# Scores of batches 1 to 3 from halves stacked on 96 rows, and the gate bias once a batch

**Profiler page.** The page is one execution under the profiler, slowest core; times in us unless marked ns, Lnnn a source line. Parts: engine busy times, 40 slices in busy tenths (PEclk is TensorE's granted clock), DMA queues, the critical chain, the costliest instruction groups (busy, mean ns, idle before and its releaser), DMA issues.

```text
span 233.7 us, 4257 instructions
## 1 busy us (share of the span) xinstructions
PE 216.4 (93%) x1160; PEld 117.4 (50%) x1160; DVE 180.3 (77%) x466; ACT 155.0 (66%) x311; POOL 158.2 (68%) x211
## 2 busy tenths in 40 slices
PE   6759889999999989799999899999999999999983
PEld 2514566867787655344544344444444444444431
DVE  4567988977897756799885989976889876768771
ACT  2348476886786669576779676676666766776661
POOL 1678997998776417888653877666685665555561
PEclk9999999999998899999999999999999999999998
DMA  5896000000000257752055567045467063466301
GB/s 176 288 420 247 4 0 1 1 3 0 0 4 0 68 137 169 179 146 39 11 164 126 126 127 181 1 141 134 126 151 205 31 169 93 105 180 158 112 3 45
DMA packets 12361, 24.94 MB, mean 107 GB/s; under 512 B 1234, under 2 KB 2228, under 8 KB 12340
## 3 DMA queue, kind: packets, MB, share of 16 engines
q1 hardware_dynamic: 12340, 24.69, 38.1%
HBM read 23.38 MB, written 1.31 MB: 106 GB/s over the span
## 4 chain that ended last, share of the span: by engine, by line
PE 54%; POOL 11%; issue 5%; ACT 2%; DVE 1%; POOLq 0%; DVEq 0%
PE bank L486 15%; PE bank L487 15%; PE bank L488 15%; POOL side_lo L1626 7%; PE bank L596 2%; POOL w_lo L1517 2%; PE bank L556 1%; PE bank L609 1%; PE bank L627 1%; PE bank L728 1%; ACT prob_t L864 1%; PE bank L617 0%; PE bank L581 0%; PE bank L580 0%; POOL rstd L1482 0%
## 5 line engine op out<-in xcount | busy, mean ns | idle before, releaser
L1626 POOL TENSOR_TENSOR side_lo<-prob_t,side_hi 128x512 f16<-128x512 f32 x67 | 77.6, 1159 | 42.0 <-ACT side_hi L993 40.4
L1361 DVE SCALAR_TENSOR_TENSOR bank<-bank,fb,score 128x512 f32<-128x512 f32 x63 | 47.6, 755 | 13.7 <-PE bank L488 12.4
L993 ACT ACTIVATE side_hi<-prob_t 128x512 f16<-128x512 f32 x67 | 42.0, 628 | 24.0 <-DVE prob_t L1370 23.8
L985 ACT ACTIVATE score<-bank,fb 128x512 f32<-128x512 f32 x68 | 46.3, 681 | 14.6 <-PE bank L488 13.7
L486 PE MATMUL bank<-xt_hi,w_hi 128*128 128x512 f16 x136 | 51.6, 379 | 0.0
L487 PE MATMUL bank<-xt_lo,w_hi 128*128 128x512 f16 x136 | 51.5, 379 | 0.0
L488 PE MATMUL bank<-xt_hi,w_lo 128*128 128x512 f16 x136 | 51.5, 379 | 0.0
L1370 DVE TENSOR_TENSOR prob_t<-bank,cw_all 128x512 f32<-128x512 f32 x63 | 43.6, 692 | 6.5
L486 PE MATMUL bank<-side_hi,w_hi 128*128 128x512 f16 (+1 forms) x69 | 26.0, 377 | 3.7 <-POOL side_lo L1626 3.5
L488 PE MATMUL bank<-side_hi,w_lo 128*128 128x512 f16 (+1 forms) x69 | 25.9, 376 | 0.0
L487 PE MATMUL bank<-side_lo,w_hi 128*128 128x512 f16 (+1 forms) x69 | 25.9, 376 | 0.0
(11 more groups left out here) (165 smaller groups left out, 365.8 us busy)
## 6 DMA issues: line engine op xcount, KB each, us to landing
cw_all<-cw_scratch SPq DMA_DIRECT2D x24, 512.0 KB, 6.2
cw_all<-cw_scratch SPq DMA_DIRECT2D x8, 384.0 KB, 5.1
w_raw<-w_in SPq DMA_DIRECT2D x3, 960.0 KB, 10.0
x<-x_in SPq DMA_DIRECT2D x4, 256.0 KB, 8.2
cw_all<-cw_scratch SPq DMA_DIRECT2D x8, 128.0 KB, 2.8
fside<-fside_in SPq DMA_DIRECT2D x1, 768.0 KB, 9.3
y_out<-x SPq DMA_DIRECT2D x3, 256.0 KB, 6.5
att<-att_in SPq DMA_DIRECT2D x1, 512.0 KB, 5.0
```

What stands on the lines that cost most here:

```text
L985: nc.scalar.activation(silu[:, par, :], bank[2 * par][:, :], ACT.Silu, bias=cols(fb, FB_B1 + j, 1)).then_inc(silu_ready, 1)
L993: nc.scalar.activation(h_hi[:, (b + r) % HBUFS, :], h_v[:, (b + r) % 2, :], ACT.Copy).then_inc(h_hi_ready, 1)
L1361: nc.vector.scalar_tensor_tensor(h_u[:, :], h_u[:, :], cols(fb, FB_B3 + j, 1), silu[:, par, :], ALU.add, ALU.mult).then_inc(u_ready, 1)
L1626: nc.gpsimd.tensor_tensor(h_lo[:, at, :], h_v[:, (b + r) % 2, :], h_hi[:, at, :], ALU.subtract)\
```

**Old kernel.**

- median of 3 runs: 234.9 us (233.45 to 235.46)
- the profiled execution: time, span: 235.44 us, 233.7 us
- TensorE busy: 216.4 us, 93%
- VectorE, ScalarE, GpSimd busy: 180.3, 155.0, 158.2 us
- mean granted TensorE clock: 0.988

**Reference program.**

```python
q = split_heads(layernorm(x) @ Wq.T + bq)                 # 16 heads of 8
k = split_heads(ctx @ Wk.T + bk)                          # 32 keys
scores = einsum('bhqd,bhkd->bhqk', q, k) / sqrt(8)
scores = where(mask == 0, -1e9, scores) + attn_bias
probs  = softmax(scores)
...
x = x + tanh(g_xattn) * (out @ Wo.T + bo)
xf = layernorm(x)
weights, indices = top-4 experts of softmax(xf @ gw + gb), by groups
x = x + tanh(g_ffn) * (sum over experts + shared expert)
```

**Change tried.**

- Batch 0 keeps its scores as they were.
- For batches 1 to 3, each group of four heads has 32 rows of queries and 32 rows of keys. DMAs stack them on 96 rows: queries as high, low, high, keys as high, high, low. GpSimd lays the stacked keys apart by head (128 columns a group). One product of 96 rows then makes all three terms of a group, and four such products, each into its own 128 columns, make a tile.
- The queue of SyncE issues 12 DMAs for the keys and 12 for the queries of each batch. TensorE waits for them at a batch's first score.
- VectorE's three and GpSimd's three key layouts of batches 1 to 3 go; GpSimd gets three of the stacked keys, and a clearing at the start. Places of the low halves of queries and of batch 1's scaling move.
- The bias of the gate's logits comes by one product of 128 columns for a batch in place of four of 32 columns, in two batches.
- Eight products of zeros are put before the transposes of batch 1's norm.

```diff
+CROWS = HPC * HD
+STACK = 3 * CROWS
@@ SyncE
+            def stack_keys():
+                sp.wait_ge(k_stack_cleared, 1)
+                sp.wait_ge(k_step, 3)
+                for s, part in enumerate((k_hi, k_hi, k_lo)):
+                    for g in range(CHUNKS):
+                        sp.dma_start(k_stack[s * CROWS:(s + 1) * CROWS, g, :],
+                                     part[g * CROWS:(g + 1) * CROWS, KEYS:BATCHES * KEYS]).then_inc(k_stacked, 16)
+            def stack_queries(b):
+                sp.wait_ge(q_hi_ready, b + 1)
+                if b == 3:
+                    sp.wait_ge(score_psum, 2 * TPB)
+                for s in (0, 2, 1):
+                    if s == 1:
+                        sp.wait_ge(q_lo_ready, b + 1)
+                    part = q_lo if s == 1 else q_hi
+                    for g in range(CHUNKS):
+                        sp.dma_start(q_stack[s * CROWS:(s + 1) * CROWS, b % 2, g, :],
+                                     part[g * CROWS:(g + 1) * CROWS, b % 2, :]).then_inc(q_stacked[b], 16)
+            stack_keys()
+            for b in range(1, BATCHES):
+                stack_queries(b)
@@ TensorE, logits
+                if soon(n):
+                    nc.tensor.matmul(product_bank(n)[:, 0:TE].rearrange("p (t e) -> p t e", t=TPB), bo_pick[:, :],
+                                     bo_rows[:, DIM:DIM + EXPERTS].unsqueeze(1).to_broadcast([2 * KEYS, TPB, EXPERTS]),
+                                     start=True, stop=True)
                 for t in range(TPB):
-                    if soon(n):
-                        nc.tensor.matmul(out, bo_pick[:, :], bo_rows[:, DIM:DIM + EXPERTS], start=True, stop=False)
@@ TensorE, scores
+                elif t.place == 0:
+                    pe.wait_ge(q_stacked[t.batch], 16 * 3 * CHUNKS)
+                    pe.wait_ge(kbd_stacked, t.batch)
...
+                for g in range(CHUNKS):
+                    mm = nc.tensor.matmul(cols(bank[t.par], g), cols(q_stack[:, t.batch % 2, g, :], t.place),
+                                          kbd_stack[0:STACK, t.batch - 1, g, :], start=False, stop=True,
+                                          skip_group_check=True)
+                mm.then_inc(score_psum, 1)
@@ TensorE, step
                 if (c, r) == (FIRST_C, 1):
+                    keep_warm(8, bank[2])
                     norm_transpose(1)
@@ ScalarE
+                if n == 2:
+                    act.wait_ge(score_psum, TPB)
+                if n == 3:
+                    act.wait_ge(q_stacked[1], 16 * 3 * CHUNKS)
+                if (c, r) == (FIRST_C, 3):
+                    query_scale(1)
                 exps(Tile(c, r, 0))
...
-                if (c, r) == (FIRST_C, 3):
-                    query_scale(1)
@@ VectorE
-                if isinstance(c, int) and (c, r) in KEYS_AT:
-                    keys_apart(KEYS_AT[c, r])
@@ GpSimd
+            nc.gpsimd.memset(k_stack[:, :, :], 0.0).then_inc(k_stack_cleared, 1)
+            def keys_stack_apart(b):
+                if b == 1:
+                    pool.wait_ge(k_stacked, 16 * 3 * CHUNKS)
+                    pool.wait_ge(own_ready, 1)
+                keys = k_stack[:, :, (b - 1) * KEYS:b * KEYS]
+                nc.gpsimd.tensor_tensor(
+                    kbd_stack[:, b - 1, :, :].rearrange("p g (h k) -> p g h k", h=HPC),
+                    keys.unsqueeze(2).to_broadcast([P, CHUNKS, HPC, KEYS]),
+                    own_head[:, :].unsqueeze(1).unsqueeze(3).to_broadcast([P, CHUNKS, HPC, KEYS]), ALU.mult)\
+                    .then_inc(kbd_stacked, 1)
-            QUERY_LO_AT = {(0, 0): 1, (0, 3): 2, (1, 2): 3}
+            QUERY_LO_AT = {(-1, 3): 1, (0, 3): 2, (1, 2): 3}
-            KEYS_AT = {(-1, 1): 1, (0, 1): 2, (1, 1): 3}
+            KEYS_AT = {(0, 0): 1, (0, 2): 2, (1, 1): 3}
```

More of the change, by code:

```diff
@@ L103, in program @@
         k_hi, k_lo = sb("k_hi", [P, BATCHES * KEYS], F16), sb("k_lo", [P, BATCHES * KEYS], F16)
-        kbd_hi = sb("kbd_hi", [P, BATCHES * HK], F16)
-        kbd_lo = sb("kbd_lo", [P, BATCHES * HK], F16)
+        kbd_hi = sb("kbd_hi", [P, HK], F16)
+        kbd_lo = sb("kbd_lo", [P, HK], F16)
+        k_stack = sb("k_stack", [P, CHUNKS, (BATCHES - 1) * KEYS], F16)
+        kbd_stack = sb("kbd_stack", [P, BATCHES - 1, CHUNKS, P], F16)
+        q_stack = sb("q_stack", [STACK, 2, CHUNKS, SEQ], F16)
+        own_head = sb("own_head", [P, HPC], F32)
         v_rep = sb("v_rep", [P, BATCHES * DIM], F32)
@@ L122, in program @@
         qf = sb("qf", [P, 2, SEQ], F32)
-        q_hi, q_lo = sb("q_hi", [P, TOKENS], F16), sb("q_lo", [P, TOKENS], F16)
+        q_hi, q_lo = sb("q_hi", [P, 2, SEQ], F16), sb("q_lo", [P, 2, SEQ], F16)
         score = sb("score", [P, TPB, HK], F32)
@@ L196, in program @@
             sem("xn_ready"), sem("xt_psum"), sem("xt_hi_ready"), sem("xt_lo_ready"))
+        k_stack_cleared, k_stacked, own_ready, kbd_stacked = (
+            sem("k_stack_cleared"), sem("k_stacked"), sem("own_ready"), sem("kbd_stacked"))
+        q_stacked = [sem(f"q_stacked{b}") for b in range(BATCHES)]
         q_psum, qf_ready, q_hi_ready, q_lo_ready = (
@@ L533, in logits @@
                     th, tl = cols(xt_hi, b * TPB + t), cols(xt_lo, b * TPB + t)
-                    if soon(n):
-                        nc.tensor.matmul(out, bo_pick[:, :], bo_rows[:, DIM:DIM + EXPERTS], start=True, stop=False)
-                    nc.tensor.matmul(out, th, gw_hi[:, :], start=not soon(n), stop=False)
-                    nc.tensor.matmul(out, th, gw_lo[:, :], start=False, stop=False)
-                    mm = nc.tensor.matmul(out, tl, gw_hi[:, :], start=False, stop=True)
+                    nc.tensor.matmul(out, th, gw_hi[:, :], start=not soon(n), stop=False, skip_group_check=soon(n))
+                    nc.tensor.matmul(out, th, gw_lo[:, :], start=False, stop=False, skip_group_check=soon(n))
+                    mm = nc.tensor.matmul(out, tl, gw_hi[:, :], start=False, stop=True, skip_group_check=soon(n))
                 mm.then_inc(logit_psum, 1)
@@ L569, in scores @@
                     return
[L570 to L574, removed]
+                if t.n == 0:
+                    pe.wait_ge(q_hi_ready, 1)
+                    pe.wait_ge(q_lo_ready, 1)
+                    pe.wait_ge(kbd_hi_ready, 1)
+                    pe.wait_ge(kbd_lo_ready, 1)
+                elif t.place == 0:
+                    pe.wait_ge(q_stacked[t.batch], 16 * 3 * CHUNKS)
+                    pe.wait_ge(kbd_stacked, t.batch)
                 if t.after(2):
@@ L580, in scores @@
                 nc.tensor.matmul(bank[t.par][:, :], ident16[:, :], cols(side_hi, t.place, HK), start=True, stop=False)
-                nc.tensor.matmul(bank[t.par][:, :], ident16[:, :], cols(side_lo, t.place, HK), start=False, stop=False)
-                split_product(bank[t.par][:, :], cols(q_hi, t.n), cols(q_lo, t.n), cols(kbd_hi, t.batch, HK),
-                              cols(kbd_lo, t.batch, HK), start=False).then_inc(score_psum, 1)
+                nc.tensor.matmul(bank[t.par][:, :], ident16[:, :], cols(side_lo, t.place, HK), start=False, stop=t.batch > 0)
+                if t.batch == 0:
+                    split_product(bank[t.par][:, :], cols(q_hi[:, 0, :], t.n), cols(q_lo[:, 0, :], t.n), kbd_hi[:, :],
+                                  kbd_lo[:, :], start=False).then_inc(score_psum, 1)
+                    return
+                for g in range(CHUNKS):
[3 more added lines that the diff above has]
+                mm.then_inc(score_psum, 1)
             def weighted_values(t):
@@ L826, in query_scale @@
                 act.wait_ge(qf_ready, n + 1)
-                nc.scalar.activation(cols(q_hi, n, SEQ), qf[:, n % 2, :], ACT.Copy).then_inc(q_hi_ready, 1)
+                if n == 2:
+                    act.wait_ge(score_psum, TPB)
+                if n == 3:
+                    act.wait_ge(q_stacked[1], 16 * 3 * CHUNKS)
+                nc.scalar.activation(q_hi[:, n % 2, :], qf[:, n % 2, :], ACT.Copy).then_inc(q_hi_ready, 1)
             def bounds(step, lo, hi):
@@ L1111, in keys_apart @@
                 nc.vector.tensor_tensor(
-                    heads(cols(kbd_hi, b, HK)), over_heads(cols(k_hi, b, KEYS)), per_head(a("head_of_row"), KEYS), ALU.mult)\
+                    heads(kbd_hi[:, :]), over_heads(cols(k_hi, b, KEYS)), per_head(a("head_of_row"), KEYS), ALU.mult)\
                     .then_inc(kbd_hi_ready, 1)
@@ L1143, in _ @@
             split_lo(0)
+            nc.vector.tensor_reduce(own_head[:, :], a("head_of_row").rearrange("p (g h) -> p h g", g=CHUNKS), AXX, ALU.add)\
+                .then_inc(own_ready, 1)
             dve.wait_ge(mask_loaded, 16)
@@ L1150, in _ @@
             dve.wait_ge(q_hi_ready, 1)
-            nc.vector.tensor_tensor(cols(q_lo, 0, SEQ), qf[:, 0, :], cols(q_hi, 0, SEQ), ALU.subtract).then_inc(q_lo_ready, 1)
+            nc.vector.tensor_tensor(q_lo[:, 0, :], qf[:, 0, :], q_hi[:, 0, :], ALU.subtract).then_inc(q_lo_ready, 1)
```

(9 more changed lines are left out.)

**Predicted.** The prediction took TensorE to pace the kernel from about 31 to 72 us. Its terms summed as 234.9 - 3.9 (less work) + 2.9 (waits for query DMAs) = 233.9 us, taken as 233.8, range 231.0 to 237.0.

**After the run.** New time over old: 1.033, so slower.

| | before | with the change |
|---|---|---|
| median | 235.18 us, 4 runs (233.45 to 235.51) | 242.45 us, 4 runs (241.22 to 244.30) |
| ratio, 95% interval | | 1.033 (1.024 to 1.043) |
| the profiled execution: time, span | 235.44, 233.7 us | 241.35, 239.6 us |
| mean granted TensorE clock, profiled | 0.988 | 0.964 |
| TensorE busy | 216.4 us | 216.2 us |

What follows compares the result with a forecast made beforehand.

Steps and rivals of the forecast that it cites:

- That TensorE paces attention and its work there is what shrinks: From about 31 to 72 us TensorE paces the kernel; each tile, holding it about 3.8 us, saves 0.21 to 0.43 us.
- the lower of the two bounds given (0.22 to 0.44): Per attention tile, the four small products were forecast to add 0.22 to 0.44 us on TensorE; 0.22 is by columns alone.
- A gain of 4.4 us from less work, 3.9 after wider waits: 12 attention tiles save 2.5 to 5.2 us, gate bias about 0.6; together about 4.4, perhaps 0.5 only widening waits.
- Waits of 2.0 and 0.9 us for twelve DMAs issued one after the other: First scores of batches 1 and 2 come 2.0 and 0.9 us later: issue 5.5 us, landing 1.6; batch 3 has room.
- The clock as an unlikely extra: Fewer columns and two new pauses might drop TensorE's clock to 1.2 GHz: one more 3.8 us tile at half speed.
- the path to slower: Strongest way to a slower kernel: TensorE's clock falls from 2.4 to 1.2 GHz, giving 237.6 us; slower by over 1%: 0.25.
- No change that matters, chance of slower 0.25: Whole kernel: 233.8 us; chances 0.30 faster by over 1%, 0.45 within 1%, 0.25 slower by over 1%.

**Why the prediction was wrong.**

The main cause of the loss is that TensorE waits for the stacked queries at the first score of batches 1 and 2, and that its clock falls around these waits. With the query DMAs and their waits left out (the narrow products then take the high queries as they lie) the kernel took 230.48 us; with them, and the waits filled with products of zeros, through which the clock stayed at 2.4 GHz, 238.48 us; the change as it is, 242.45 us. So some 12.0 us hang on the DMAs, of which 8.0 remain when the clock is kept. The narrow products with all the rest gave 3.7 us against the 234.18 us of before in the same group of runs. (The change ran in the group of the 235.18 us, 7.3 us slower than before there.)

How the 12.0 us split in the change itself is read best from where tiles begin, as the filled waits were 1.8 us longer than the change's own. Up to the first feed-forward product its profiled execution loses 10.6 us to the one without the DMAs: 3.3 us by a later start of batch 1, 2.1 us in the wait ahead of batch 2, and the other 5.3 us in the tiles behind the two waits, through 14.2 us of which TensorE works at half clock. The waits and the clock cost about as much as each other.

- **That TensorE paces attention and its work there is what shrinks:** right in the main, though not all of what is taken from it comes back, as the next point shows. The four small products took 0.22 us a tile, the lower of the two bounds given (0.22 to 0.44), so 0.43 us a tile goes. The Trainium skill, page TensorE: Matmul & The Clock Gate, section "Wait — 56ns, not 53.3ns?", has 55.6 ns for a product of 128 columns at full clock; the trace agrees with 0.055 us.
- **A gain of 4.4 us from less work, 3.9 after wider waits:** of the right size, 3.7 us (4.4 us between the two profiled executions at the first feed-forward product), but partly by luck. From tile 4 to tile 12 the kernel without the DMAs took 29.56 us against 31.65 before, 2.1 us for eight tiles, where eight times 0.43 and 0.6 for one batch's shorter logits (1.1 us before, 0.5 after; the prediction had 0.6 for two batches) would be 4.0; in the 41 us from 31 us on, TensorE is busy for 38.4 us in place of 40.4. About half of the work removed became idle time. The rest of the gain, 2.3 us, falls after the start of tile 12, where the last four tiles and the second shorter logits would give as much, but also where the kernel before ran more than 3 us at half clock and the one without the DMAs did not. How the two share it, and why that fall is gone, wasn't tested.
- **Waits of 2.0 and 0.9 us for twelve DMAs issued one after the other:** the mechanism was right, and this is the first step that failed, by its size. From the end of a batch's high queries to its first score the prediction added up 7.1 us, 5.5 of issue and 1.6 of landing; the trace of the change has 9.4 us for batch 1 and 8.8 for batch 2. The issue of one DMA was taken as 0.46 us from three small loads out of memory; from SBUF to SBUF it was 0.62 us from one to the next, so twelve took 7.5 us for batch 2, and 8.0 for batch 1, where one of them took 1.1. The landing was about as taken: 1.9 us from the start of an issue, 1.3 from the end of the last one. TensorE also came to batch 1 sooner, at 30.72 us where its score began at 31.57 before, so that it sat idle for 4.1 us ahead of batch 1, which began 3.2 us later than before, and for 2.1 us ahead of batch 2. High queries that ended 1.1 us earlier than was forecast made up for a part of it. With eight DMAs a batch (the high queries' products with the keys' low halves left out) the first wait was 2.6 us, 1.6 of them by one late landing (an estimate), and the second none. The Trainium skill, page DMA: Bandwidth & Descriptors, section "Issuing engines are not separate DMA queues", calls the time to start a DMA usually small beside the DMA itself; here one issue was 0.62 us beside 1.9 us from issue to landing, but twelve in a row came to 7.5 us and more, so the measurement decides.
- **The clock as an unlikely extra:** the second step that failed. It was priced at 3.8 us for one tile, in the path to slower, and left out of the sum; it cost 4.0 us by the kernel with filled waits, and 5.3 us by where tiles begin. The prediction had put two new pauses and fewer columns side by side, but no rows of before told how they act together. The runs tell a part of it. With the waits filled, or with no waits, the narrow products ran at full clock in the profiled executions. With the waits and the wide products of before (batch 0's keys in all batches; 239.89 us), the clock was at half for 4.1 us of TensorE's work after the first wait and did not fall after the second. With the waits and the narrow products it was at half for 7.4 and 6.8 us, with TensorE busy throughout. Whether the second fall hangs on the narrow products or on a wait that was 0.23 us longer stays open.
- **No change that matters, chance of slower 0.25:** wrong by both steps, which push the same way: the waits were longer than was forecast, and the clock that fell around them cost about as much again.

**What to carry to other kernels.**

Where a few wide products are exchanged for many small DMAs and narrow ones, first count the DMAs between the last producer and the first consumer, times the issue time of that kind of copy, on the one queue that issues them: here it was mostly the serial issue, 7.5 of the 8.8 us that batch 2 took from its queries to its first score, and not the bytes, that TensorE waited for. Then ask what the pacing engine does in that wait: here the clock that fell around two waits of 6.2 us in all cost about 5 us more. The gain from less work on the pacing engine should be discounted too: here about half of it turned into idle time within the same stretch.

**What the runs showed of the hardware.**

- The time that SyncE takes to issue a DMA differed with its kind more than with its bytes: 0.62 us from one to the next for 32 rows of SBUF to SBUF, at 32 KB (2.49 us for four) as at 6 KB (5.04 us for eight); 0.46 us for loads of 16 KB from memory to SBUF; 0.31 to 0.33 us for 64 KB from SBUF to memory. Single issues took much longer now and then: 1.1 us in the profiled execution of the change, 1.8 and 1.4 us in that with filled waits.
- A TensorE that is busy without a gap can stay at 1.2 GHz: for 7.4 us after a wait of 4.1 us with narrow products, for 6.8 us after a wait of 2.6 us with narrow products, and for 4.1 us after a wait of 3.5 us with wide ones. A wait of 2.06 us followed by narrow products was followed by a fall, one of 1.83 us followed by wide ones was not.
- The clock fell 1.3 us into the wait of 4.1 us, 1.5 us after the end of the wait of 2.06 us, and in the kernel before at 74.5 us, with TensorE busy all the time from 72 us on.
